# Experts' second layer in three half-precision products, first layers two tiles ahead

**Trace summary.** How to read it: one execution, slowest core, us unless ns; L and a number is a source line. 1 busy time by engine, 2 the same in 40 slices (tenths; PEclk the granted TensorE clock), 3 DMA queues, 4 the chain that set the end, 5 groups by cost and what they waited for, 6 DMA issues and landing times.

```text
span 572.0 us, 14235 instructions
## 1 busy us (share of the span) xinstructions
PE 505.2 (88%) x4784; PEld 296.4 (52%) x4784; DVE 466.8 (82%) x1344; ACT 319.6 (56%) x546; POOL 276.4 (48%) x315
## 2 busy tenths in 40 slices
PE   1888888888888886799999999989999999999992
PEld 1344443443434442589999999634444444444442
DVE  7798989889898978687777777679988999898953
ACT  1466566565656564434444444366676666766660
POOL 1076767777677767200000000076666666656571
PEclk9999999999999998899999999999999999999995
DMA  7511212121111114245555555412332333333431
GB/s 237 171 57 56 64 60 78 61 66 58 64 56 57 44 47 129 76 122 152 150 149 148 146 158 147 115 52 79 83 80 79 97 102 85 84 79 89 102 89 55
DMA packets 79620, 54.72 MB, mean 96 GB/s; under 512 B 8896, under 2 KB 74944, under 8 KB 79296
## 3 DMA queue, kind: packets, MB, share of 16 engines
q1 hardware_dynamic: 70352, 36.57, 22.7%
q0 software_dynamic: 8192, 16.79, 10.1%
q10 hardware_dynamic: 1008, 0.46, 0.3%
HBM read 29.94 MB, written 23.86 MB: 94 GB/s over the span
## 4 chain that ended last, share of the span: by engine, by line
PE 73%; DVE 13%; ACT 6%; issue 5%; POOL 3%; DVEq 0%; POOLq 0%; ACTq 0%
PE bank L1477 10%; PE pair L1368 7%; PE pair L1221 6%; PE pair L1211 6%; PE bank L1245 5%; PE bank L1379 5%; PE bank L1343 5%; PE pair L1234 3%; PE bank L1192 3%; PE bank L1201 3%; POOL v_space L473 3%; PE bank L1386 3%; PE pair L1458 3%; ACT mxT L510 2%; DVE mx L759 2%
## 5 line engine op out<-in xcount | busy, mean ns | idle before, releaser
L473 POOL DMA_INDIRECT v_space<-y_rows,slot x128 | 122.3, 955 | 42.9 <-issue 39.5
L423 POOL DMA_INDIRECT x_rows<-xn,slot x128 | 124.5, 973 | 37.0 <-issue 37.0
L996 DVE TENSOR_REDUCE mx<-pair 128x16 f32<-128x1024 f32 x64 | 78.0, 1221 | 17.0 <-PE pair L1211 16.9
L607 ACT ACTIVATE e_space<-pair 128x1024 f32<-128x1024 f32 x64 | 65.5, 1024 | 41.9 <-PE pair L1368 41.8
L759 DVE TENSOR_REDUCE mx<-pair 128x16 f32<-128x1024 f32 x64 | 78.0, 1218 | 6.2 <-PE pair L1221 5.5
L516 ACT ACTIVATE e_space<-pair 128x1024 f32<-128x1024 f32 x64 | 65.7, 1026 | 31.1 <-PE pair L1234 31.1
L460 POOL COPY slot<-y_slots 128x8 uint32<-128x8 uint32 x16 | 3.0, 188 | 160.0 <-DMA y_rows<-y_tile 137.4
L1477 PE MATMUL bank<-w_sb,hid 128*128 x568 | 75.2, 276 | 0.0
L1477 PEld LDWEIGHTS bank<-w_sb,hid 128*128 128x128 f32 x568 | 69.0, 192 | 1.7 <-issue 0.6
L660 ACT ACTIVATE xt_hi<-pair 128x256 f16<-128x256 f32 x71 | 27.2, 383 | 60.4 <-PE pair L1458 60.4
L1221 PE MATMUL pair<-key_hi,stack 64*128 64x512 f16 x256 | 51.0, 386 | 2.5 <-ACT e_space L516 1.3
(11 more groups left out here) (157 smaller groups left out, 1093.0 us busy)
## 6 DMA issues: line engine op xcount, KB each, us to landing
x_tile<-x_rows SPq DMA_DIRECT2D x71, 128.0 KB, 2.3
y_rows<-y_tile SPq DMA_DIRECT2D x71, 128.0 KB, 1.9
xb<-in_x SPq DMA_DIRECT2D x16, 256.0 KB
x_back<-in_x SPq DMA_DIRECT2D x16, 256.0 KB, 3.7
out<-res SPq DMA_DIRECT2D x16, 256.0 KB
w_sb<-in_w SPq DMA_DIRECT2D x2, 1024.0 KB, 6.7
x_rows<-xn,slot POOLq DMA_INDIRECT x128
v_space<-y_rows,slot POOLq DMA_INDIRECT x128
```

Source lines behind the costliest of these rows:

```text
L423: pool.indirect_dma_start(x_rows[:, :], bass.IndirectOffsetOnAxis(ap=slot[:, b.q, r * BT + t:r * BT + t + 1], axis=0), xn[:, b.q, t], None ...
L473: pool.indirect_dma_start(y_got[:, b.k, n], None, y_rows[:, :], bass.IndirectOffsetOnAxis(ap=slot[:, b.q, n:n + 1], axis=0)).then_inc(gath ...
L607: nc.scalar.activation(e_query[:, b.k, i], fm[:, :], ACT.Exp).then_inc(qs_free, 1)
L996: nc.vector.tensor_reduce(out=mx[:, t], in_=src[:, :].rearrange("p (h m) -> p h m", h=H), axis=AX.X, op=ALU.max, negate=True).then_inc(qmx ...
```

**Timings so far.**

- time, median of 3 runs: 576.98 us (576.85 to 577.25)
- the profiled execution: 574.06 us, span 572.0 us
- busy in the span: TensorE 88%, VectorE 82%, ScalarE 56%, GpSimd 48%
- second stage, 310 to 320 us: TensorE 10.00 of 10 us, VectorE 6.93, ScalarE 4.72, GpSimd 0.00, granted clock 1.00
- GpSimd's subtraction of 128x512 into half precision (L429): 1.17 us each, x4
- first product of the second layer (L1477): 239.47 us
- last row scattered by GpSimd (L423): 228.35 us, 0.95 us long

**Reference program.**

```python
logits = jnp.einsum('bsd,de->bse', input, Wg)
probs = jax.nn.softmax(logits, axis=-1)
top_vals, top_idx = jax.lax.top_k(probs, TOP_K)
...
h = jnp.einsum('ebsd,edh->ebsh', xm, W1) + b1[:, None, None, :]
h = jax.nn.relu(h)
y = jnp.einsum('ebsh,ehd->ebsd', h, W2) + b2[:, None, None, :]
out = jnp.sum(y * jnp.moveaxis(scores, -1, 0)[..., None], axis=0)
...
x = x + _L0_attn_ref(xn, ...) + _L0_ffn_ref(xn, ...)
```

**Change tried.** The second layer's weights and the hidden values are split into high and low half-precision parts, and three products (high-high, high-low, low-high) replace each single-precision one. ScalarE makes the high part of both halves of a tile's hidden values in one copy, GpSimd the low part in one subtraction. In each engine's list for tile j, turning and splitting now belong to tile j+3, the first layer to tile j+2, the high part of the hidden values to tile j+1. SyncE's list stores tile j-3 after loading for tile j+4. The low parts of the weights are made by GpSimd, all after its last scatter.

```diff
-        hid = [sb("hid0", [P, 2, TR]), sb("hid1", [P, 2, TR])]
+        hid = sb("hid", [P, 2, HC, TR])
+        hid_hi, hid_lo = sb("hid_hi", [P, 2, HC, TR], F16), sb("hid_lo", [P, 2, HC, TR], F16)
...
+            LATE = 3
...
-                if j.n:
-                    store_tile(tile(j.n - 1))
+                if j.n >= LATE:
+                    store_tile(tile(j.n - LATE))
...
+            def hidden_low(j):
+                pool.wait_ge(hhi_ready, j.n + 1)
+                nc.gpsimd.tensor_tensor(out=hid_lo[:, j.i % 2], in0=hid[:, j.i % 2], in1=hid_hi[:, j.i % 2],
+                                        op=ALU.subtract).then_inc(hlo_ready, 1)
...
-                if b.n in (4, 7, 10):
-                    first_layer_low(b.n // 3 - 1)
+                if b.n == 0:
+                    biases(0)
+                    biases(1)
...
-            first_layer_low(3)
-            biases(0)
-            biases(1)
+            for n in range(E // 2):
+                first_layer_low(n)
+            for n in range(E // 2):
+                second_layer_low(n)
+            for n in range(TILES):
+                hidden_low(tile(n))
...
             def hidden_first(j, e):
                 act.wait_ge(z_done[0], j.n + 1)
-                if type(j.n) is not int or j.n >= 2:
+                if j.n >= 2:
+                    act.wait_ge(hlo_ready, j.n - 1)
...
+            def hidden_high(j):
+                act.wait_ge(h_ready[0], j.n + 1)
+                act.wait_ge(h_ready[1], j.n + 1)
+                if j.n >= 2:
                     act.wait_ge(y_done, j.n - 1)
+                nc.scalar.activation(hid_hi[:, j.i % 2], hid[:, j.i % 2], ACT.Copy).then_inc(hhi_ready, 1)
 
             def tile_body(j, own, ahead):
+                if later(j, 1):
+                    hidden_high(later(j, 1))
+                if later(j, 3):
+                    tile_high(later(j, 3))
                 if later(j, 2):
-                    tile_high(later(j, 2))
-                if later(j, 1):
-                    hidden_first(later(j, 1), ahead)
+                    hidden_first(later(j, 2), ahead)
...
             def tile_body(j, own, ahead):
+                if later(j, 3):
+                    tile_low(later(j, 3))
                 if later(j, 2):
-                    tile_low(later(j, 2))
-                if later(j, 1):
-                    hidden_second(later(j, 1), ahead)
+                    hidden_second(later(j, 2), ahead)
                 if j.n == TILES - 2:
                     qstack(block_at(1), 0)
                 keep_y(j, own)
...
             def result(j, e):
-                pe.wait_ge(h_ready[0], j.n + 1)
-                pe.wait_ge(h_ready[1], j.n + 1)
+                pe.wait_ge(hlo_ready, j.n + 1)
+                if j.n == 0:
+                    pe.wait_ge(w_ready, E)
...
-                        last = mm(y_ps[j.i % 2][:, t * P:(t + 1) * P], hid[c][:, j.i % 2, t * P:(t + 1) * P],
-                                  w2_sb[:, bass.ds(HC * e + c, 1)], start=(t == 0 and c == 0), stop=(t == TT - 1 and c == HC - 1),
-                                  skip_group_check=True)
+                        for h, w in ((hid_hi, w2_hi), (hid_hi, w2_lo), (hid_lo, w2_hi)):
+                            last = mm(y_ps[j.i % 2][:, t * P:(t + 1) * P], h[:, j.i % 2, c, t * P:(t + 1) * P],
+                                      w[:, bass.ds(HC * e + c, 1)], start=(t == 0 and c == 0 and h is hid_hi and w is w2_hi),
+                                      stop=(t == TT - 1 and c == HC - 1 and h is hid_lo), skip_group_check=True)
...
             def tile_body(j, own, ahead):
+                if later(j, 3):
+                    turn_tile(later(j, 3))
                 if later(j, 2):
-                    turn_tile(later(j, 2))
-                if later(j, 1):
-                    hidden(later(j, 1), ahead)
+                    hidden(later(j, 2), ahead)
...
                 result(j, own)
```

More of the change, by code:

```diff
@@ L67, in favor_moe_block @@
     START_AT = 2 * ROW_AT
-    W_SCALE = 2.0 ** 6
+    W_SCALE = 2.0 ** 3
     EPS = 1e-6
@@ L106, in favor_moe_block @@
         w2_sb = sb("w2_sb", [P, HC * E, D])
+        w2_hi, w2_lo = sb("w2_hi", [P, HC * E, D], F16), sb("w2_lo", [P, HC * E, D], F16)
         b2_sb = sb("b2_sb", [P, E, D])
@@ L202, in favor_moe_block @@
         starts_ready, tab_ready, zeroed = sems("starts_ready tab_ready zeroed")
-        whi_done, w_ready, b2_ready = sems("whi_done w_ready b2_ready")
+        whi_done, w2hi_done, w_ready, b2_ready = sems("whi_done w2hi_done w_ready b2_ready")
+        hhi_ready, hlo_ready = sems("hhi_ready hlo_ready")
         tile_in, y_stored = [sem(f"tile_in{n}") for n in range(NX)], [sem(f"y_stored{n}") for n in range(NX)]
@@ L313, in look_up @@
             def look_up(n, count):
-                ex = experts_of(engine, n, min(count + 1, TILES - n) if type(n) is int else count + 1)
-                return list(zip(ex, (*ex[1:], None)))
+                ex = (*experts_of(engine, n, min(count + 2, TILES - n)), None, None)
+                return [(ex[i], ex[i + 2]) for i in range(count)]
             return look_up
@@ L384, in _ @@
             over_tiles(sp, tile_body, NX, rows_ahead)
-            store_tile(tile(TILES - 1))
+            for n in range(TILES - LATE, TILES):
+                store_tile(tile(n))
             def store(n, k):
@@ L429, in first_layer_low, with second_layer_low @@
                 nc.gpsimd.tensor_tensor(out=w1_lo[:, e], in0=w1_sb[:, e], in1=w1_hi[:, e], op=ALU.subtract).then_inc(w_ready, 1)
+            def second_layer_low(n):
+                pool.wait_ge(w2hi_done, 2 * n + 2)
+                e = slice(4 * n, 4 * n + 4)
+                nc.gpsimd.tensor_tensor(out=w2_lo[:, e], in0=w2_sb[:, e], in1=w2_hi[:, e], op=ALU.subtract).then_inc(w_ready, 1)
+            def hidden_low(j):
+                pool.wait_ge(hhi_ready, j.n + 1)
+                nc.gpsimd.tensor_tensor(out=hid_lo[:, j.i % 2], in0=hid[:, j.i % 2], in1=hid_hi[:, j.i % 2],
+                                        op=ALU.subtract).then_inc(hlo_ready, 1)
             def biases(n):
@@ L545, in second_layer @@
             def second_layer(n):
-                e = slice(4 * n, 4 * n + 4)
-                nc.scalar.activation(b1_sb[:, e], b1_sb[:, e], ACT.Copy, scale=W_SCALE)
-                nc.scalar.activation(w2_sb[:, e], w2_sb[:, e], ACT.Copy, scale=1 / W_SCALE).then_inc(w_ready, 1)
+                e = slice(4 * (n // 2), 4 * (n // 2) + 4)
+                if n % 2 == 0:
+                    nc.scalar.activation(b1_sb[:, e], b1_sb[:, e], ACT.Copy, scale=W_SCALE)
+                    nc.scalar.activation(w2_hi[:, e], w2_sb[:, e], ACT.Copy, scale=W_SCALE).then_inc(w2hi_done, 1)
+                else:
+                    act.wait_ge(w2hi_done, n)
+                    nc.scalar.activation(w2_sb[:, e], w2_sb[:, e], ACT.Copy, scale=W_SCALE).then_inc(w2hi_done, 1)
             def body(b):
@@ L561, in body @@
                         first_layer(b.n - 1)
-                    if s == 0 and 9 <= b.n < 13:
-                        second_layer(b.n - 9)
+                    if s == 3 and 1 <= b.n < 9:
+                        second_layer(b.n - 1)
                     if nb and s == 1:
@@ L663, in hidden_first @@
                 act.wait_ge(z_done[0], j.n + 1)
-                if type(j.n) is not int or j.n >= 2:
+                if j.n >= 2:
+                    act.wait_ge(hlo_ready, j.n - 1)
+                nc.scalar.activation(hid[:, j.i % 2, 0], z_ps[0][j.i % 2][:, 0:TR], ACT.Relu,
+                                     bias=b1_sb[:, bass.ds(HC * e, 1)]).then_inc(h_ready[0], 1)
+            def hidden_high(j):
+                act.wait_ge(h_ready[0], j.n + 1)
+                act.wait_ge(h_ready[1], j.n + 1)
+                if j.n >= 2:
                     act.wait_ge(y_done, j.n - 1)
-                nc.scalar.activation(hid[0][:, j.i % 2], z_ps[0][j.i % 2][:, 0:TR], ACT.Relu,
-                                     bias=b1_sb[:, bass.ds(HC * e, 1)]).then_inc(h_ready[0], 1)
+                nc.scalar.activation(hid_hi[:, j.i % 2], hid[:, j.i % 2], ACT.Copy).then_inc(hhi_ready, 1)
             def tile_body(j, own, ahead):
+                if later(j, 1):
+                    hidden_high(later(j, 1))
+                if later(j, 3):
+                    tile_high(later(j, 3))
                 if later(j, 2):
-                    tile_high(later(j, 2))
-                if later(j, 1):
-                    hidden_first(later(j, 1), ahead)
+                    hidden_first(later(j, 2), ahead)
                 if j.n == TILES - 2:
@@ L676, in tile_body @@
                     queries_high(block_at(1), 1)
-            act.wait_ge(w_ready, 8)
+            act.wait_ge(w2hi_done, E)
+            ex = experts_of(ACTIVATION, 0, 2)
             tile_high(tile(0))
             tile_high(tile(1))
-            hidden_first(tile(0), experts_of(ACTIVATION, 0, 1)[0])
+            hidden_first(tile(0), ex[0])
```

(34 more changed lines are left out.)

**After the run.** New time over old: 1.0254, so slower.

The kernel after takes 591.33 us (median of 4 runs, 590.78 to 591.85) against 576.91 us for the kernel before on the same chip: ratio 1.0254, interval 1.0236 to 1.0272, 14.4 us slower. The profiled execution has a span of 589.2 us (572.0 before).

What follows compares the result with a forecast made beforehand. A ring through ScalarE and VectorE was to set the second stage's tile: 7 to 12 us more, plus up to 1 us at the start, the first stage gaining and losing about a microsecond; 587 us predicted, range 578 to 597.

Steps and rivals of the forecast that it cites:

- the tiles' part: Second stage: the ring's 1.86 to 1.93 us per tile against 1.76 adds 7 to 12 us over some 69 tiles.
- the ring: Second stage: waits through ScalarE's copy, tile's high part, VectorE's low part and relu close once per tile, 1.86 to 1.93 us.
- the start's part: Start of second stage: eight subtractions follow the last scatter; first second layer nearer 240.5 than 239.5 us, up to 1 us added.
- TensorE's own gain: Second stage: twelve products need about 0.7 us, replacing 0.89; TensorE alone allows 1.57 us per tile, some 14 us less overall.
- The first stage: First stage: gains and loses about a microsecond.
- The other side of the forecast: Second stage: more overlap lets ScalarE's 1.6 or TensorE's 1.57 us set the tile, near 566 us; faster by over 0.2%: 0.15.
- The stores three tiles late: Second stage: the late stores move no data and should change nothing.

**Why the direction and the range were right, and one term was not.**

**Main cause.** The change costs 14.4 us (591.33 against 576.91 us), in two parts of similar size. A ring of waits through ScalarE and VectorE sets a tile at 1.83 us where TensorE had set it at 1.76, and the stretch from the first to the last second layer of the 71 tiles grew from 127.8 to 134.3 us. And the second stage starts late: from the last scatter to the first second layer it takes 19.0 us instead of 11.1, of which 3.5 us are one VectorE subtraction that GpSimd's subtractions of the weights held up. These parts are from one profiled execution of each kernel, whose spans differ by 17.2 us and not 14.4. The other 2.8 us lie ahead of the last scatter and behind the last second layer, and the profiled execution before was itself 2.8 us shorter than the median, so the two parts need not add up to just 14.4. The tiles' part is the firmer one: the stretch took 134.2 to 134.5 us in five profiled executions of kernels with this order in the ring.

**Direction and range.** The forecast, 587 us within 578 to 597 and slower at 0.81, named the ring as the reason, and the ring is one of the two causes. That the time lies so near is in part luck: the tiles' part came out below the 7 to 12 us forecast, at 6.5, and the start's part, 7.9 us in place of at most 1, made up for it.

**TensorE's own gain was read rightly.** The forecast put the twelve half-precision products at about 0.7 us in place of 0.89 and TensorE alone at 1.57 us per tile. In the trace after, turns mostly follow at 1.55 to 1.8 us in three tiles of four, and the twelve products start within 0.79 us (311.94 to 312.73). None of it reached the end: from 310 to 340 us TensorE is busy 27.53 of 30 us, and was never idle before.

**The ring was right, its length a little high.** The forecast named it: the copy of the hidden values, the tile's high part, its low part, the relu, and the next copy, once per tile whatever the look-ahead, 1.86 to 1.93 us. It measures 0.53 + 0.40 + 0.34 + 0.56 = 1.83 us. The copy took 0.53 us to the next start, where 0.62 or 0.55 was put. Two runs show that it binds. With the tile's low part computed twice the kernel took 611.0 us and the tiles 19.9 us more, 0.34 us in each turn of the ring. With the same work put beside the ring, on the same engine, the tiles took 134.2 us, none more, and the copies of hidden values still followed at 1.83 us. The forecast's 7 to 12 us for this term measured 6.5, and the ring's pace is not all of it. From the seventh tile to the 69th the cost was 6.9 us, and the first tiles and the end together gave 0.6 back. About 4 of the 6.9 us are the ring's 1.83 against 1.77 us. About 2.5 are twelve copies of hidden values that start later than the ring allows, ten of them released by TensorE's second layer, which comes late behind a lookup of the tiles' experts. The forecast had no term for the lookups. One lookup for eight tiles in place of four left the stretch at 134.5 us; as each lookup then takes longer, that doesn't show that they cost nothing.

**The step that failed is the start, put at up to 1 us.** It counted eight subtractions of 1.17 us behind the last scatter and had the first second layer at 240.5 us; it came at 248.9. The subtractions ended at 239.8 us, about as counted. What was missed is what they and the new order did to the others:

- 3.5 us: VectorE's subtraction of the query maxima, with both inputs in SBUF, stood at 3.54 us instead of 0.23, until GpSimd's run ended. With a wait that starts GpSimd's last four subtractions behind it, it took 0.23 us, the stretch from last scatter to first second layer fell from 19.0 to 15.5 us, and the kernel took 589.0 us. The lower granted clock there (0.67 and 0.66 from 230 to 250 us, 0.84 and 0.93 with the wait) is a small part at most: from the first turn to the first second layer it took 6.7 us, and 6.4 with the wait.
- 4.4 us remain in that run against before. By its trace and that of before, 1.4 lie ahead of the maxima's subtraction, 0.8 between it and the first turn, where two experts are now looked up ahead of the turn, and 2.1 between the first turn and the first second layer, which now has three tiles' first layers, the copy and GpSimd's subtraction ahead of it. These three were read from traces and not tried one by one.

**The first stage was put at gains and losses of about a microsecond.** The last scatter starts 1.5 us later in the profiled execution. Here too GpSimd held an operation of VectorE, in the kernel after and in the eight variants of it that were run:

```profile
40.55 2.83 DVE L855 TENSOR_TENSOR row_if_chosen<-is_choice,rank 128x64 f32<-128x64 f32 x1
```

```profile
40.80 2.49 POOL L450 TENSOR_TENSOR b_sb<-b_sb,bp_sb 128x512 f32<-128x512 f32 x2
```

The operation on VectorE usually takes 0.22 us; GpSimd's two additions of the biases, moved to this place by the change, end at 43.29 us and it at 43.38. In the six variants with the same first stage, with this stall in them as well, the last scatter started at 228.5 to 231.0 us, against 228.4 before, so the net cost of the first stage is between 0 and 2.7 us and is not settled.

**The shared access to SBUF.** Both stalls are of VectorE operations with two inputs in SBUF; beside GpSimd's subtractions in the second stage, VectorE's low part of the tile, with one input in SBUF and one in PSUM, keeps its 0.42 us. By the Trainium skill, SBUF — State Buffer, Who interferes with whom, a VectorE instruction with two SBUF inputs contends with a GpSimd instruction that reads SBUF, and one with at most one SBUF input does not, outside VectorE's two-port modes. The trace agrees: 3.54 us against 0.22 us for a reduction with one input beside the same run. The same page of the Trainium skill says, under SBUF: two separate sides, that the one that starts first has the shared ports "for the whole instruction"; here VectorE came in during the first of four back-to-back GpSimd instructions of 1.14 us and was held until the fourth had ended, so the measured hold is the run, not one instruction.

**The other side of the forecast, 566 us if copy and splits overlapped more, did not come about:** the copies follow at 1.83 us. The stores three tiles late were not tried alone. In the trace after VectorE's bias step waits for TensorE in the steady part and not for a store, as before, so nothing speaks for a part in the time.

**What opening the ring would bring was misjudged in the study too.** With ScalarE's tile step ahead of the copy the kernel took 595.3 us, and not 577 as expected: a chain of turn, high part, copy, GpSimd's subtraction, second layer closes every two tiles in 3.59 us, and the lookups once in four tiles lie open in it. This was read from its trace. With lookups once in eight tiles that order took 592.0 us. Moving the weights' subtractions into the first stage gave 592.0 us: 3.9 us came back at the start of the second stage, and the last scatter was 5.3 us later.

**What to carry to other kernels.**

When a pipeline is deepened, write each engine's list of steps for one tile and look for a ring that leads from a step to the same step of the next tile; a deeper look-ahead doesn't shorten it, and where it is longer than each engine's own work, as the 1.83 us here, its length is the tile. To test for such a ring, put the same extra work once into it and once beside it on the same engine. Before work moves to GpSimd, look at which VectorE operations with two SBUF inputs run in that stretch: here a run of GpSimd instructions held one of them until its end, and a wait that orders the two paid for itself (589.0 against 591.3 us). And a table by stage shows how much of a right total is two misses that offset each other.

**What the runs showed of the hardware that was not expected.**

- A VectorE operation of 0.23 us took 3.54 us beside four back-to-back GpSimd subtractions and ended 0.09 us after the last of them; another of 0.22 us took 2.83 us beside two.
- The granted clock was 0.67 from 230 to 240 us and 0.66 from 240 to 250 us after (0.83 and 1.00 before), where TensorE waited 4.21 us for that operation. At the lower level, 1.2 GHz, half-precision products of 256 columns follow at 0.21 us, as at the first tile's, and at the higher, 2.4 GHz, at 0.11 us, as in the steady part.
- A lookup for eight tiles takes longer than one for four: TensorE idled 0.9 us ahead of the turn behind it, and 0.6 us with four. Half as many lookups therefore left the tiles at 134.5 against 134.3 us in one order of steps, and brought 4.3 us in the other, where they lie on the path.
- The same third stage took 6.6 us more in one execution than in another (212.6 against 206.0 us), with a granted clock of 0.67 to 0.77 in its first 30 us in place of 0.83 and then 1.00.
